# Value blocks three heads wide, and separate statistics and counters for three stages, in a two-layer attention and mixture-of-experts kernel

## What was changed

The value tile `vbd` is stored three heads wide (27 columns instead of 72, of which the last window uses 18), and a chunk's matmul writes only the heads of its window. Windows of neighbouring chunks overlap, so each half goes through its even chunks first (start flag on chunk 0) and then its odd ones (stop flag on chunk 3). `vbd` moves behind the tiles of stage b that are written first, and the waits on `a_pv` that the overlap needed leave `part` and the first `th`; the wait of `us` stays. Row statistics get six slots, two for each of stages a, b and c, each stage has its own three counters, and stage a gets its own transposed output `ot_a`. Some waits on the own engine's counters are added. The order numbers of all streams are new; of them the tables of PE are shown.

```diff
+WINDOW = [(0, 3), (1, 4), (3, 6), (4, 7), (6, 8)]
...
     "pe.experts": (
-        (85.75, 105.08, 113.41, 120.42, 128.30, 135.62, 142.38, 150.07,),
-        (95.96, 105.97, 114.24, 121.58, 129.01, 136.33, 143.08, 150.78,),
-        (98.04, 107.21, 114.94, 122.27, 129.71, 137.03, 144.23, 151.47,),
-        (98.86, 108.12, 115.85, 123.08, 130.48, 137.72, 145.04, 152.17,),
-        (99.77, 108.82, 116.54, 123.77, 132.28, 138.42, 146.84, 152.98,),
-        (100.77, 109.51, 117.24, 125.65, 132.97, 140.29, 147.54, 153.68,),
-        (103.66, 110.21, 117.93, 126.34, 133.67, 140.99, 148.68, 154.37,),
-        (104.37, 112.19, 119.73, 127.61, 134.93, 141.68, 149.37, 155.07,),
+        (79.71, 104.23, 112.47, 122.05, 129.40, 136.63, 143.88, 151.59,),
+        (81.92, 104.94, 114.51, 122.76, 130.11, 137.34, 144.59, 152.87,),
+        (91.45, 105.75, 115.21, 123.46, 130.81, 138.39, 145.28, 153.56,),
+        (93.67, 106.80, 116.46, 124.15, 131.50, 139.09, 146.09, 154.26,),
+        (94.36, 109.69, 117.15, 124.84, 132.20, 140.00, 147.46, 154.95,),
+        (96.46, 110.39, 117.85, 125.77, 132.89, 140.69, 148.28, 155.65,),
+        (102.58, 111.08, 119.65, 127.57, 134.69, 142.49, 148.97, 156.34,),
+        (103.52, 111.77, 120.69, 128.26, 135.83, 143.19, 150.89, 157.03,),
     ),
     "pe.fill": (
-        (11.08, 11.95, 13.80, 17.74, 23.59, 28.12, 32.62, 33.09, 39.88, 42.54, 42.98, 44.08, 44.51, 48.77, 49.21,
-         50.31, 51.84, 53.79, 55.11, 56.54, 56.98, 58.41, 59.51, 60.05, 61.49, 62.04, 62.93, 64.58, 66.11, 67.21,
-         67.64, 69.16, 69.59, 70.68, 71.11, 72.11, 72.54, 73.41, 73.97, 74.66, 76.67, 77.36, 79.14, 79.83, 81.52,
-         82.22, 84.24, 84.93, 86.46, 87.15, 89.16, 89.85, 91.63, 92.32, 93.58, 94.27, 96.65, 97.35,),
+        (9.92, 11.47, 13.31, 18.05, 23.32, 28.51, 32.77, 33.23, 39.33, 42.51, 43.94, 49.54, 52.15, 53.58, 54.02,
+         56.55, 57.21, 58.09, 58.96, 61.39, 61.82, 63.38, 63.81, 65.56, 65.99, 67.51, 67.94, 69.37, 69.81, 70.69,
+         71.13, 72.00, 72.65, 73.19, 74.20, 74.63, 76.38, 76.81, 78.33, 79.02, 80.42, 81.23, 82.62, 83.43, 85.22,
+         85.92, 87.91, 88.60, 90.06, 90.75, 92.16, 92.85, 95.07, 95.77, 97.39, 98.08, 99.87, 100.56,),
     ),
     "pe.scores_a": (
-        (10.41, 19.48, 25.34, 31.95, 40.75, 54.44, 58.84, 66.54,),
-        (12.82, 20.50, 26.67, 33.96, 41.42, 55.54, 60.49, 80.53,),
-        (15.89, 22.59, 30.96, 36.71, 46.04, 57.41, 63.36, 82.91,),
+        (10.80, 16.40, 25.08, 33.89, 38.66, 46.12, 54.89, 60.39,),
+        (12.33, 20.44, 26.42, 34.56, 39.76, 47.87, 55.56, 62.26,),
+        (15.40, 21.89, 30.69, 36.01, 42.94, 52.58, 59.39, 68.37,),
     ),
...
     "pe.step_a": (
-        (21.49, 27.67, 36.25, 43.63, 49.86, 62.48, 71.66, 93.02,),
-        (26.02, 33.52, 40.31, 47.26, 53.35, 70.03, 72.98, 95.09,),
-        (26.45, 34.96, 43.41, 49.64, 54.22, 70.46, 84.02, 95.53,),
-        (29.86, 37.70, 44.95, 50.74, 65.01, 75.36, 88.06, 101.48,),
-        (35.17, 38.80, 47.69, 52.27, 68.08, 78.06, 90.55, 102.58,),
-        (42.42, 61.92, 73.85, 85.63, 94.97, 99.65, 106.67, 114.12,),
-        (47.04, 64.36, 76.45, 87.85, 95.74, 100.48, 107.91, 115.63,),
-        (59.95, 71.55, 83.91, 93.47, 98.75, 105.78, 112.08, 122.97,),
+        (21.44, 25.97, 35.55, 42.06, 49.09, 57.64, 70.24, 73.62,),
+        (22.89, 30.26, 37.13, 44.59, 54.45, 58.52, 71.56, 89.30,),
+        (25.75, 33.67, 41.84, 48.87, 56.99, 61.06, 72.43, 89.84,),
+        (27.42, 37.56, 45.03, 49.97, 64.46, 75.28, 84.13, 98.78,),
+        (31.69, 40.76, 46.79, 51.07, 66.43, 77.25, 86.83, 101.26,),
+        (37.00, 63.26, 74.08, 83.31, 93.55, 106.44, 120.57, 138.04,),
+        (44.38, 64.25, 75.07, 86.61, 97.17, 107.49, 121.84, 139.78,),
+        (61.28, 73.08, 81.12, 89.73, 105.64, 116.35, 136.53, 145.98,),
     ),
...
-        ot = sb("ot", [128, 2, 256])
+        ot, ot_a = sb("ot", [128, 2, 256]), sb("ot_a", [128, 2, 128])
         xh_a, xh_b, xh_c = sb("xh_a", [128, 2, D]), sb("xh_b", [128, 2, D]), sb("xh_c", [128, 2, D])
-        st, ag = sb("st", [128, 2, 6]), sb("ag", [128, 2, 2])
-        var, scale = sb("var", [128, 2]), sb("scale", [128, 2])
+        st, ag = sb("st", [128, 6, 6]), sb("ag", [128, 6, 2])
+        var, scale = sb("var", [128, 6]), sb("scale", [128, 6])
         lg, lr = sb("lg", [128, 24]), sb("lr", [128, 24])
...
             us = sb("us", [128, 2, E0 - EP, F0], on=experts_stage)
-        vbd = sb("vbd", [128, B, 2, PC // 2, HH * OW])
         kbd = sb("kbd", [128, 2, HK])
+        sb("before_values", [128, 4 * F0 + E0 * F0 + 2 * F0 + EP * F0 - 2 * HK])
+        vbd = sb("vbd", [128, B, 2, PC // 2, 3 * OW])
         with ExitStack() as third_stage:
...
         a_ot, a_ot_done, a_y, a_y_done = sem("a_ot"), sem("a_ot_done"), sem("a_y"), sem("a_y_done")
-        ln_chain, ln_var, ln_scale = sem("ln_chain"), sem("ln_var"), sem("ln_scale")
+        ln_chain, ln_var, ln_scale = [[sem(f"ln_{what}_{stage}") for stage in "abc"] for what in ("chain", "var", "scale")]
         a_xh, a_xt, a_xt_done = sem("a_xh"), sem("a_xt"), sem("a_xt_done")
...
         def chunk(t, j):
             return p[:, t % 2, :, :].rearrange("p h k -> p (h k)")[:, j * 128:(j + 1) * 128]
+        def ln_slot(n):
+            return 2 * (n // B) + n % 2
         def four_heads(products, i):
...
                         src = v_rows[key:key + n, :, :, :].rearrange("k t (a h) o -> k (t a) h o", a=2)
-                        sp.dma_start(vbd[row:row + n, :, :, c, h * OW:(h + 1) * OW].rearrange("p t a o -> p (t a) o"),
+                        at = (h - WINDOW[c][0]) * OW
+                        sp.dma_start(vbd[row:row + n, :, :, c, at:at + OW].rearrange("p t a o -> p (t a) o"),
                                      src[:, :, h, :]).then_inc(v_diag, 16)
             def more_loads():
...
             def inverse_root(n):
-                pool.wait_ge(ln_var, n + 1)
-                u = slice(n % 2, n % 2 + 1)
-                ps.tensor_tensor(scale[:, u], var[:, u], root[:, 0:1], ALU.pow).then_inc(ln_scale, 1)
+                stage, t = divmod(n, B)
+                pool.wait_ge(ln_var[stage], t + 1)
+                u = slice(ln_slot(n), ln_slot(n) + 1)
+                ps.tensor_tensor(scale[:, u], var[:, u], root[:, 0:1], ALU.pow).then_inc(ln_scale[stage], 1)
             def setup():
...
                 yield
-                if t == 0:
-                    pool.wait_ge(a_pv, B)
                 wait(pool, b_gb, t)
...
                 wait(act, a_y, t - 1)
-                ac.activation(ot[:, t % 2, 0:128], bank[MISC][:, 0:128], ACT.Copy).then_inc(a_ot_done, 1)
+                ac.activation(ot_a[:, t % 2, :], bank[MISC][:, 0:128], ACT.Copy).then_inc(a_ot_done, 1)
                 yield
...
             def experts(t):
...
                     yield
-                    if t == 0 and e == 0:
-                        act.wait_ge(a_pv, 6)
                     act.wait_ge(b_h, t * E0 + e + 1)
...
                                  AX.X, ALU.max).then_inc(done, 1)
-            def row_stats(t):
-                ve.bn_stats(out=st[:, t % 2, :], in_=xr[:, t, :]).then_inc(ln_chain, 1)
+            def row_stats(n):
+                stage, t = divmod(n, B)
+                wait(dve, ln_chain[stage], 2 * t)
+                ve.bn_stats(out=st[:, ln_slot(n), :], in_=xr[:, n % B, :]).then_inc(ln_chain[stage], 1)
             def row_mean(n):
-                dve.wait_ge(ln_chain, n * 2 + 1)
-                ve.bn_aggr(out=ag[:, n % 2, :], in_=st[:, n % 2, :]).then_inc(ln_chain, 1)
+                stage, t = divmod(n, B)
+                dve.wait_ge(ln_chain[stage], t * 2 + 1)
+                wait(dve, (a_xh, b_xh, c_xh)[stage], t - 1)
+                ve.bn_aggr(out=ag[:, ln_slot(n), :], in_=st[:, ln_slot(n), :]).then_inc(ln_chain[stage], 1)
             def row_var(n, twice=False):
-                u = n % 2
-                dve.wait_ge(ln_chain, n * 2 + 2)
+                u, (stage, t) = ln_slot(n), divmod(n, B)
+                dve.wait_ge(ln_chain[stage], t * 2 + 2)
+                wait(dve, ln_scale[stage], t - 1)
                 ve.tensor_scalar(var[:, u:u + 1], ag[:, u, 1:2], 1.0 + EPS if twice else 1.0,
-                                 EPS * EPS if twice else EPS, ALU.mult, ALU.add).then_inc(ln_var, 1)
+                                 EPS * EPS if twice else EPS, ALU.mult, ALU.add).then_inc(ln_var[stage], 1)
             def normed(t, n, xh, xt_sem, xh_sem, last=None):
-                u = t % 2
-                dve.wait_ge(ln_scale, n + 1)
+                u, r = t % 2, ln_slot(n)
+                dve.wait_ge(ln_scale[n // B], t + 1)
                 wait(dve, xt_sem, t - 1)
...
                     ve.memset(xh[:, u, D - 1:D], last)
-                ve.tensor_scalar(xh[:, u, 0:width], xr[:, t, 0:width], ag[:, u, 0:1], scale[:, u:u + 1],
+                ve.tensor_scalar(xh[:, u, 0:width], xr[:, t, 0:width], ag[:, r, 0:1], scale[:, r:r + 1],
                                  ALU.subtract, ALU.mult).then_inc(xh_sem, 1)
```

(114 more changed lines are left out.)

## What the kernel has to compute

```python
x = x + L0_xattn(layernorm(x), ctx, ctx, mask)   # 16 heads of 8; masked softmax over 77 keys; projections Wq, Wk, Wv, Wo with biases
x = x + L0_ffn(layernorm(x))      # 8 experts, (a * sigmoid(b)) of 256 each, the top two by softmax, one shared Wo
x = x + L1_xattn(layernorm(x), ctx)              # 16 heads of 64; softmax; w_out; times tanh(gate)
x = x + L1_ffn(layernorm(x))      # 16 experts of 64 with silu, top two, and a shared expert of 128
```

## Where the time went without the edit

| what | before |
|---|---|
| median of 3 runs | 270.91 us (269.65 to 272.2) |
| the profiled execution's own time | 267.99 us |
| its span | 266.2 us |
| PE busy | 253.9 us (95%) |
| DVE busy | 205.3 us (77%) |
| ACT busy | 152.7 us (57%) |
| POOL busy | 151.1 us (57%) |
| granted clock of PE | 1.00 throughout |

### One profiled run, no edit

How to read it: one execution, slowest core, us unless ns; L and a number is a source line. 1 busy time by engine, 2 the same in 40 slices (tenths; PEclk the granted TensorE clock), 3 DMA queues, 4 the chain that set the end, 5 groups by cost and what they waited for, 6 DMA issues and landing times.

```text
span 266.2 us, 5066 instructions
## 1 busy us (share of the span) xinstructions
PE 253.9 (95%) x1582; PEld 208.0 (78%) x1582; DVE 205.3 (77%) x657; ACT 152.7 (57%) x393; POOL 151.1 (57%) x164
## 2 busy tenths in 40 slices
PE   7889999999999999889999999979999999999995
PEld 5655787978987878668877767558888898998894
DVE  5798754498457459899998988998999977866650
ACT  3477756657535255877656766455565647545441
POOL 7849686958110003879885899444656555533330
PEclk9999999999999999999999999999999999999999
DMA  7966152360038886930000000003335300000000
GB/s 195 375 157 40 23 147 66 108 159 0 2 88 202 191 198 144 361 78 1 0 0 2 1 1 0 2 0 100 116 113 168 100 1 4 11 10 12 21 10 22
DMA packets 38171, 21.49 MB, mean 81 GB/s; under 512 B 12336, under 2 KB 35072, under 8 KB 38016
## 3 DMA queue, kind: packets, MB, share of 16 engines
q1 hardware_dynamic: 37424, 20.89, 29.8%
q10 hardware_dynamic: 720, 0.27, 0.4%
HBM read 15.02 MB, written 5.77 MB: 78 GB/s over the span
## 4 chain that ended last, share of the span: by engine, by line
PE 59%; DVE 13%; DMA 12%; issue 6%; ACT 4%; POOL 2%; SPq 2%; DVEq 0%; ACTq 0%; POOLq 0%
PE bank L1345 7%; PE bank L1347 7%; PE bank L1346 7%; PE bank L1573 7%; PE bank L1636 6%; DMA vw_scratch<-vws 5%; PE bank L1547 5%; PE bank L1442 4%; PE bank L1469 4%; PE bank L1589 3%; PE bank L1562 3%; DMA xr<-x_in 3%; PE bank L1458 2%; DMA w_last<-w1last_in 2%; DVE ub L1216 2%
## 5 line engine op out<-in xcount | busy, mean ns | idle before, releaser
L681 POOL TENSOR_TENSOR scale<-var,root 128x1 f32<-128x1 f32 x24 | 13.4, 557 | 38.5 <-DVE var L1107 38.2
L1093 DVE TENSOR_REDUCE mx<-bank 128x6 f32<-128x462 f32 (+1 forms) x48 | 27.6, 576 | 8.1 <-PE bank L1443 7.5
L1345 PE MATMUL bank<-w_hi,lhs_hi 128*128 128x512 f32 x64 | 28.1, 438 | 1.7 <-DVE ub L1216 1.6
L1216 DVE SCALAR_TENSOR_TENSOR ub<-th,bank 128x256 f32<-128x256 f32 x64 | 25.7, 413 | 5.0 <-ACT th L916 4.4
L780 POOL TENSOR_TENSOR inter<-z,comb 128x512 f32<-128x512 f32 x16 | 16.8, 1047 | 18.5 <-DVE comb L1323 12.5
L916 ACT ACTIVATE th<-bank 128x256 f32<-128x256 f32 x64 | 23.5, 381 | 5.8 <-PE bank L1347 5.4
L769 POOL TENSOR_TENSOR p<-p,rinv 128x1232 f32<-128x1232 f32 x8 | 18.3, 2283 | 14.6 <-DVE rinv L1258 14.6
L1347 PE MATMUL bank<-w_hi,lhs_lo 128*128 128x512 f32 x64 | 25.2, 394 | 0.0
L1346 PE MATMUL bank<-w_lo,lhs_hi 128*128 128x512 f32 x64 | 25.2, 394 | 0.0
L724 POOL TENSOR_TENSOR kbd<-k_t,hmask_s 128x462 f32<-128x462 f32 (+1 forms) x24 | 20.4, 878 | 5.2 <-PE bank L1443 4.4
L1442 PE MATMUL bank<-kbd,q_t 128*128 128x462 f32 (+1 forms) x48 | 20.9, 517 | 0.6 <-POOL kbd L724 0.6
(11 more groups left out here) (182 smaller groups left out, 728.9 us busy)
## 6 DMA issues: line engine op xcount, KB each, us to landing
vw<-vw_scratch SPq DMA_DIRECT2D x8, 640.0 KB, 4.6
vw_scratch<-vws SPq DMA_DIRECT2D x8, 320.0 KB, 3.2
w_s<-w1t_in SPq DMA_DIRECT2D x8, 256.0 KB, 3.6
w_last<-w1last_in SPq DMA_DIRECT2D x8, 256.0 KB, 4.3
vw_scratch<-vws SPq DMA_DIRECT2D x4, 256.0 KB, 3.7
wide_s<-gu_in SPq DMA_DIRECT2D x1, 1024.0 KB, 4.9
vw_scratch<-vws SPq DMA_DIRECT2D x4, 192.0 KB, 3.3
down_s<-down_in SPq DMA_DIRECT2D x1, 576.0 KB, 6.4
```

The lines of the kernel that those rows point to most:

```text
L1093: ve.tensor_reduce(mx[:, t % 2, h0:h1], src[:, 0:(h1 - h0) * K].rearrange("p (h k) -> p h k", k=K), AX.X, ALU.max).then_inc(done, 1)
L1216: ve.scalar_tensor_tensor(out=ub[:, e, :], in0=th[:, e % 4, :], scalar=1.0, in1=bank[e % 4][:, 0:F0], op0=ALU.add, op1=ALU.mult).then_inc( ...
L1345: te.matmul(dst, a_hi_, b_hi_, start=True, stop=False)
```

## Forecast, written ahead of the run

It took the transfer-bound value stores to set the chain between about 80 and 105 us, then DVE to bound stage b: 270.9 + 3.3 (later stores) - 1.65 (fewer gate operations) = 272.5 us, range 267.0 to 277.0 us.

## Timing with the edit

The kernel now needs 1.2% more time.

| what | before | changed |
|---|---|---|
| median of 20 runs each | 269.23 us | 272.47 us |
| ratio, 95% interval | 1 | 1.0116 (1.0099 to 1.0134) |
| span of the profiled execution | 266.2 us | 269.8 us |
| PE / DVE busy | 253.9 / 205.3 us | 255.5 / 205.1 us |

What follows compares the result with a forecast made beforehand.

Steps and rivals of the forecast that it cites:

- Narrower blocks give PE nothing: Value matmuls on PE: width does not set the pace, ten of 72 columns take 1.07 us, 107 ns each.
- More stage a work ahead of the first folded value: PE ahead of first folded value: two score groups, six transposes, a batch of value matmuls add 3.3 us.
- The stores start and end that much later because transfers bind them: Value stores, about 80 to 105 us: their chain is bound by transfers, so they start and end 3.3 us later.
- Four gate operations fewer behind the last fill: DVE-bound stage b: two first-batch experts, not six, behind the last fill; four gate operations of 413 ns, 1.65 us, leave.
- The other side: DVE takes up experts during stores; stage b some 4 us earlier, 267 us; chance 0.28 of faster by over 1%.

Runs made afterwards that it cites:

- the seven pieces moved alone and half the stores: Changed kernel in the old order, seven stage a pieces moved ahead of the first folded value, every second value store left out; 1.0232 of before.
- the four experts moved alone: Changed kernel in the old order, four more first-batch experts and half the last batch's value product moved ahead of the last fill; 1.0363 of before.

## Afterwards

### Why the prediction was right in its direction and what failed in it

The main cause of the 1.2% is the order of PE's work ahead of the first router, not the code. PE is full there, the new order puts 25 more matmul records ahead of the first router (the routing of stage b's first batch, which waits for the last table fill), and PE reaches it 4.0 us later (104.79 us instead of 100.83 us, by the copy of its logits). With the old order table put back and all the rest of the change kept, the kernel took 0.998 of before (0.9933 to 1.0025); with the old order up to the first router and the new one behind it 1.0036 (0.9996 to 1.0075). From the first router to the last result of stage b the changed kernel wins 1.6 us back (71.3 against 72.9 us), and behind stage b it loses 1.2 us (93.7 against 92.5 us).

- Narrower blocks give PE nothing. Held: ten records of value matmuls take 1.03 us with 27 columns and 1.07 us with 72. The Trainium skill, "TensorE: Matmul & The Clock Gate", section "LDWEIGHTS (loading the stationary operand)", says that a weight load takes its time by the weights' columns alone; its formula gives 107 ns for 128, an estimate by that page, and the pace of 103 to 107 ns here agrees with a queue that is set by weight loads.
- More stage a work ahead of the first folded value (two groups of scores, six transposes, a batch of value matmuls) delays it by 3.3 us. The mechanism held, the size was low: it came 5.2 us late. The term that was too small is the batch of value matmuls, put at 1.07 us. This is the price of ten records, and a batch leaves twenty, two for each of its ten chunks: eight batches have 160 in the kernel before. A batch is 2.1 us, and one projection (two records, about 0.2 us) was left out. With both the sum is about 4.5 us, an estimate from these rows.

```profile
L1469 PE MATMUL bank<-vbd,pt x160: 223/275/330, 28.4 to 104.7; 128*128 128x72 f32 x160
```

PE's busy time and records up to the first folded value and up to the first router, in the kernel before and then in the changed one (below: stretch, length, PE, PEld, DVE, ACT, POOL, clock, DMA; the x are records), say the same: 34 and 25 records more, 5.4 and 4.0 us more of busy time, and no more idle time. The 0.7 us between 4.5 and 5.2 us lie within the spread: with the old order in the changed code the first folded value came at 74.38 us, and at 73.59 us in the kernel before.

```profile
0.00:73.59 73.59, 70.01 (x461) 55.39 (x462) 50.70 (x126) 44.61 (x95) 52.02 (x56) 1.00 0.44 115
0.00:100.50 100.50, 96.28 (x602) 76.78 (x603) 65.98 (x167) 55.72 (x120) 53.67 (x59) 1.00 0.53 131
```

```profile
0.00:78.76 78.76, 75.37 (x495) 60.04 (x496) 54.86 (x138) 46.28 (x99) 50.74 (x57) 1.00 0.42 107
0.00:104.38 104.38, 100.32 (x627) 80.45 (x628) 67.21 (x170) 56.76 (x122) 51.84 (x59) 1.00 0.50 125
```

- The stores start and end that much later because transfers bind them. This step failed, though the times came (the load behind the last store is issued at 108.3 us, 3.9 us late). From the first folded value to the first router PE is idle for 0.67 of 25.62 us in the changed kernel and for 0.64 of 26.91 us in the kernel before; stores that landed at once could have brought the router forward by no more than that. What is late is PE's own work. The pieces of stage a that the sum counts stand ahead of the first router in the old order too, only behind the first folded value; on a full PE their move delays the first store, but by itself not the router. What is new there is other work, of the same size by chance: by the order tables two more experts (six matmuls at 0.23 us), a whole value product (2.1 us), and one transposition less stand ahead of the first router, 3.3 us more in all, an estimate from these rows, of the 4.0 us that were measured.
- Four gate operations fewer behind the last fill give 1.65 us back, as DVE bounds stage b. The size came, up to the end of stage b: 1.6 us less from the first router to its last result. With the old order up to the router, where the four experts stand behind the last fill again, this stretch took 73.0 us, as before. That the gate operations gave it is not shown. Between the two marks their time fell by 1.0 us (24.4 to 23.4 us). That of three short operations of the router fell by 9.9 us (19.0 to 9.1 us), as fewer of them ran beside POOL, and that of six normalizations (`xh_b`) rose by 5.1 us (2.1 to 7.2 us). And DVE is not full just behind the router any more: from 100 to 120 us it did 18.11 us of work before and 13.46 us now, where the first router, on which all weighing of experts depends, starts only at 104.8 us and not at 100.8 us.

That stretch in the same view, first of the kernel before and then of the changed one:

```profile
100.00:120.00 20.00, 18.07 (x106) 14.82 (x105) 18.11 (x80) 14.14 (x49) 13.05 (x17) 1.00 0.65 191
```

```profile
100.00:120.00 20.00, 18.13 (x101) 15.05 (x101) 13.46 (x65) 12.62 (x41) 12.52 (x15) 1.00 0.81 234
```

- No term stood for the time behind stage b. There the new order took 93.7 us and not 92.5 us, 93.6 us with the old order up to the router, and 95.3 us with every second store left out; in the six other kernels with the old order behind the router it was 92.4 to 92.6 us, as before. Which of its pieces costs the 1.2 us stays open.
- The other side, stage b 4 us earlier because DVE takes up experts while the stores run. It did not come: the first result of stage b came 0.4 us later, not earlier. That it was so little in spite of the late router is in part a loan. The layer-norm tails of the last batches had been put behind it, and stage b takes 57.4 us from its first result to its last where it took 55.4 us. The run with the old order up to the router shows the same loan without the late router: the first result 2.5 us earlier, the span 267.0 us against 266.2 us.

The sum had +3.3 and -1.65 us. The profiled executions show +4.0 us up to the first router, -1.6 us from there to the end of stage b and +1.2 us behind it. That the predicted 272.5 us and the measured 272.47 us agree so closely is chance: the start of the sum, 270.91 us, lay 1.7 us above the median of the 20 runs, and the forecast rise was half of the measured one.

### What to carry to other kernels

Freeing waits makes other orders possible; it does not make them better. Where several engines run one fixed, woven order, ask which event opens the next stage (here the first router of stage b, which needs the last table fill) and count the work that the new order puts ahead of it on the engine that is full; work taken early from behind that event is a gain only if the engine that bounds the next stage then has something else to do. A first result that comes earlier can be a loan: measure from the same event to the end.

To tell whether a transfer binds, count how long the full engine stands idle ahead of the event: a DMA on the chain that ended last, at 0.77 of its stretch, was not what held this kernel back, as PE was idle for 0.67 of 25.62 us. A run with part of the transfers left out says more only if those left out are the ones on the chain; here the kept ones were.

To price a group of operations from a row, count its records against the source: ten records were taken for a batch of ten matmuls and were half of it, 1.07 us for 2.1 us.

### What the runs showed of the hardware that was not expected

Short DVE operations can last as long as a POOL operation beside them. In the changed kernel a normalization of stage b on DVE (`xh_b`), which takes 0.34 to 0.42 us in all eight batches of the kernel before, took 1.97 us while POOL's weighing ran (timeline: start us, us, engine, line):

```profile
122.48 1.89 POOL L756 TENSOR_TENSOR part<-ub,comb 128x1024 f32<-128x1024 f32 x1
122.49 1.97 DVE L1127 TENSOR_SCALAR xh_b<-xr,ag,scale 128x127 f32<-128x127 f32 x1
```

The Trainium skill, "SBUF — State Buffer", section "Who interferes with whom", tells of a pair of ports that DVE and POOL share and that one of them holds for a whole instruction; the 1.97 us beside 1.89 us agree with that. Stage b has one such weighing for each batch, in either order, and the order decides which operation meets it. In the kernel before it is short operations of the router: one on a column of 128 x 1, `s<-ssum,s`, lasts from 0.15 to 1.85 us, and the 1.85 us lie within a weighing of 1.96 us. In the changed kernel three of the eight normalizations `xh_b` last 1.73 to 1.98 us.

PE's clock fell behind a short wait, but such a wait is not enough. In the kernel with the new order up to the first folded value it was granted 1.00 until 52 us, had stood idle for 0.98 us up to 50.2 us, waiting for DVE's `o_n`, and was then granted 0.50, the lower of the two levels, 1.2 GHz, from 53 to about 56 us:

```profile
50.22 2.39 PE L1797 MATMUL bank<-vbd,pt 128*128 128x27 f32 x20 [0.98 <-DVE o_n L1475]
```

The same kernel with half the stores did the same behind a wait of 0.95 us. The profiled execution of the changed kernel runs the same pieces there without that wait, and its clock stays at 1.00. But with the seven pieces moved alone and half the stores PE waited 1.61 us up to 66.69 us, with the four experts moved alone 2.06 us up to 85.76 us, and the clock stayed at 1.00 behind both. What made it fall stays open.
